# Cross-attention on one core: the first four context tiles of the next batch are turned in the scores' PSUM banks

### Which function is being tuned?

```python
def reference(x, ctx_1024, ...):             # x [8,128,512], ctx_1024 [8,2048,512]
    x = x + _L0_xattn_ref(_layernorm(x), ctx_1024, ctx_1024, ...)   # 16 heads of 64, over 2048 context rows
    x = x + _L0_attn_ref(_layernorm(x), ...)  # 8 heads, 20 rounds of row and column normalisation
    x = x + _L0_ffn_ref(_layernorm(x), ...)   # 8 experts, top 1
    return x

def _L0_xattn_ref(query, value, key, Wq, bq, Wk, bk, Wv, bv, Wo, bo):
    q = (einsum('btd,dhk->bthk', query, Wq) + bq) / sqrt(64)
    k = einsum('bsd,dhk->bshk', key, Wk) + bk
    v = einsum('bsd,dhk->bshk', value, Wv) + bv
    probs = softmax(einsum('bshk,bthk->bhts', k, q), axis=-1)
    attn = einsum('bhts,bshk->bthk', probs, v)
    return einsum('bthk,hkd->btd', attn, Wo) + bo
```

### What was edited?

At the steps k = 0 and k = 1 (m = 47 and 48) of a boundary the two context tiles no longer go through the two banks of `fills`. PE turns tile u (0 to 3) into bank u of `scores`, with both tiles of the step after `weigh` and `transpose`, just ahead of the step's own fill (`edge_fill`). It waits for the tile's load and for the exponential of bank u of head 12. ACT and DVE evict both tiles in one go, ahead of the step's own fill and after everything else of the step (`edge_hi`, `edge_lo`). The order numbers stay. The step's own fill at m = 47 now waits for the eviction of the fill of step 45, and at m = 48 for that of tile 1 (`fill_room`). The scores of head 13 (step 49) also wait for the eviction of tile 3. The steps k = 2 to 7 and the last batch are as before. The parts stand in the file's order: the helpers, PE's functions and PE's step, ACT's helper and its step, DVE's helper and its step.

```diff
+    def fill_room(m, last):
+        at_edge = {FIRST_CTX: fill_no(FIRST_CTX - 2), FIRST_CTX + 1: ctx_no(1)}
+        return at_edge[m] + 1 if not last and m in at_edge else fill_no(m, last) - 1
...
+            def edge_fill(b, u):
+                pe.wait_ge(ctx_in[u % NS], 16 * (ST // NS * (b + 1) + u // NS + 1))
+                pe.wait_ge(exped, 64 * b + 4 * (FIRST_CTX // 4 + 1) + u + 1)
+                for t in range(DT):
+                    last = nc.tensor.transpose(pS[:, 512 * u + P * t:512 * u + P * t + P], stage[:, u % NS, P * t:P * t + P], ident[:, :])
+                last.then_inc(filled, 1)
...
-            def fill(no, seq, i, j):
+            def fill(room, seq, i, j):
...
-                pe.wait_ge(fill_lo, no - 1)
+                pe.wait_ge(fill_lo, room)
...
+                if h == FIRST_CTX // 4 + 2 and not last:
+                    pe.wait_ge(fill_lo, PRO + PER * b + ctx_no(3) + 1)
...
-                            if turn:
+                            if turn and k >= 2:
                                 bank[0] = ctx_no(2 * k) % 2
                                 ctx_fill(PRO + PER * b + ctx_no(2 * k), b + 1, 2 * k)
...
-                            if turn:
+                            if turn and k >= 2:
                                 bank[0] = ctx_no(2 * k + 1) % 2
                                 ctx_fill(PRO + PER * b + ctx_no(2 * k + 1), b + 1, 2 * k + 1)
+                            if turn and k < 2:
+                                edge_fill(b, 2 * k)
+                                edge_fill(b, 2 * k + 1)
                             if more:
                                 bank[0] = fill_no(m) % 2
-                                fill(PRO + PER * b + fill_no(m, last), 4 * b + g + 1, i, j)
+                                fill(PRO + PER * b + fill_room(m, last), 4 * b + g + 1, i, j)
...
+            def edge_hi(no, u):
+                act.wait_ge(filled, no + 1)
+                nc.scalar.copy(ctx_hi[:, :, P * u:P * u + P],
+                               pS[:, 512 * u:512 * u + 512].rearrange("p (t s) -> p t s", t=DT)).then_inc(fill_hi, 1)
...
+                            if turn and k < 2:
+                                for u in (2 * k, 2 * k + 1):
+                                    edge_hi(PRO + PER * b + ctx_no(u), u)
...
+            def edge_lo(no, u):
+                dve.wait_ge(fill_hi, no + 1)
+                nc.vector.tensor_tensor(ctx_lo[:, :, P * u:P * u + P],
+                                        pS[:, 512 * u:512 * u + 512].rearrange("p (t s) -> p t s", t=DT),
+                                        ctx_hi[:, :, P * u:P * u + P].bitcast(F32), ALU.subtract).then_inc(fill_lo, 1)
...
+                            if turn and k < 2:
+                                for u in (2 * k, 2 * k + 1):
+                                    edge_lo(PRO + PER * b + ctx_no(u), u)
```

More of the change, by code:

```diff
@@ L387, in _ @@
                 bank[0] = m % 2
-                fill(ST + m, 0, m // 4, m % 4)
+                fill(ST + m - 1, 0, m // 4, m % 4)
             for b in range(batches - 1):
```

### What did one profiled run look like?

The page is one execution under the profiler, slowest core; times in us unless marked ns, Lnnn a source line. Parts: engine busy times, 40 slices in busy tenths (PEclk is TensorE's granted clock), DMA queues, the critical chain, the costliest instruction groups (busy, mean ns, idle before and its releaser), DMA issues. The chain is left out here.

```text
span 3247.2 us, 61883 instructions
## 1 busy us (share of the span) xinstructions
PE 3067.8 (94%) x25870; PEld 2681.5 (83%) x25870; DVE 1685.5 (52%) x2791; ACT 1446.7 (45%) x2978; POOL 116.0 (4%) x88
## 2 busy tenths in 40 slices
PE   6899999999999999999999999999979889989997
PEld 5788888888888888888888888888846689979997
DVE  5355655655565556556555655655533665540001
ACT  3355555555555555555555555555532430012111
POOL 0000000000000000000000000000040220100001
PEclk9799999999999999999999999999989855589998
DMA  7311221121122112112211211211170000118661
GB/s 311 111 51 39 75 65 43 39 76 58 39 75 65 45 44 74 54 39 75 65 45 46 76 49 39 75 52 46 33 190 1 17 34 0 58 73 301 249 229 61
DMA packets 234635, 252.87 MB, mean 78 GB/s; under 512 B 22301, under 2 KB 169917, under 8 KB 233908
## 3 DMA queue, kind: packets, MB, share of 16 engines
q1 hardware_dynamic: 232852, 241.46, 23.3%
q0 software_dynamic: 1280, 4.20, 0.4%
q10 hardware_dynamic: 288, 4.19, 0.3%
HBM read 215.09 MB, written 34.70 MB: 77 GB/s over the span
## 5 line engine op out<-in xcount | busy, mean ns | idle before, releaser
L272 PE MATMUL fills<-wv_group,ctxT_hi 128*128 128x256 f32 x4096 | 777.5, 285 | 1.3 <-DVE ctxT_lo L477 0.6
L280 PE MATMUL fills<-ctxT_hi,wk_pairs 128*128 128x512 f32 x2048 | 702.6, 404 | 0.6 <-DVE keys L492 0.6
L272 PEld LDWEIGHTS fills<-wv_group,ctxT_hi 128*128 128x128 f32 x4096 | 644.7, 189 | 23.9 <-issue 20.6
L492 DVE SCALAR_TENSOR_TENSOR keys<-fills,bk,keys 64x512 fp32r<-64x512 f32 x512 | 383.9, 750 | 406.0 <-ACT keys L409 402.3
L272 PE MATMUL fills<-wv_group,ctxT_lo 128*128 128x256 f32 x2048 | 572.1, 279 | 0.0
L409 ACT ACTIVATE keys<-fills,bk 64x512 fp32r<-64x512 f32 x512 | 349.9, 683 | 402.2 <-PE fills L280 399.0
L280 PEld LDWEIGHTS fills<-ctxT_hi,wk_pairs 128*128 128x128 f32 x2048 | 384.8, 188 | 102.2 <-issue 23.8
L280 PE MATMUL fills<-ctxT_lo,wk_pairs 128*128 128x512 f32 x1024 | 400.6, 391 | 0.0
L485 DVE TENSOR_TENSOR values<-fills,values 128x512 fp32r<-128x512 f32 x256 | 176.7, 690 | 416.7 <-ACT values L404 416.7
L272 PEld LDWEIGHTS fills<-wv_group,ctxT_lo 128*128 128x128 f32 x2048 | 386.7, 189 | 0.0
L529 DVE TENSOR_TENSOR probsT<-probsT_ps,probsT 128x512 fp32r<-128x512 f32 x504 | 348.3, 691 | 68.1 <-ACT probsT L441 59.5
(11 more groups left out here) (215 smaller groups left out, 3019.0 us busy)
## 6 DMA issues: line engine op xcount, KB each, us to landing
e_w<-in_L_ffn_W SPq DMA_DIRECT2D x64, 1024.0 KB, 8.8
ctx_stage<-in_ctx SPq DMA_DIRECT2D x128, 256.0 KB, 3.0
wv_group<-wv_split SPq DMA_DIRECT2D x64, 512.0 KB, 4.8
wk_pairs<-wk_split SPq DMA_DIRECT2D x128, 256.0 KB, 3.3
q<-q_split SPq DMA_DIRECT2D x256, 64.0 KB, 2.7
q_split<-p_qb SPq DMA_DIRECT2D x16, 512.0 KB, 3.7
o_parts<-o_half SPq DMA_DIRECT2D x128, 64.0 KB, 1.8
a_ua<-o_parts SPq DMA_DIRECT2D x32, 256.0 KB, 5.2
```

The costliest lines, as they stand in the source:

```text
L272: last = nc.tensor.matmul(pJ[:, bank[0], 256 * k:256 * k + 256], c[:, t, s:s + P], wv[:, w, t, :], start=t + n == 0, stop=t == DT - 1 and ...
L280: last = nc.tensor.matmul(pJ[:, bank[0], :], wk[:, p, w, t, :], c[:, t, 512 * j:512 * j + 512], start=t + n == 0, stop=t == DT - 1 and n == 2)
L492: last = nc.vector.scalar_tensor_tensor(out=keys[lo_rows(j), x, 512 * j:512 * j + 512], in0=pJ[DK * a:DK * a + DK, bk_, :], scalar=bk_sb[h ...
```

### How fast was the old version?

| | |
|---|---|
| three runs | 3251.17 us (median), 3250.95, 3255.56 |
| profiled execution | 3249.1 us, of which the span from first to last instruction is 3247.2 us |
| mean granted clock of TensorE | 0.941 of full speed |
| PE busy | 3067.8 us, 94% of the span |
| DVE, ACT busy | 1685.5 us (52%), 1446.7 us (45%) |

### Faster or slower?

Faster: a run takes 0.68% less time than it did.

The changed kernel takes 3230.27 us (median of 6 runs, 3225.34 to 3233.72) against 3251.91 before on the same chip: ratio 0.9932, 95% interval 0.9921 to 0.9942, so 21.6 us less. The forecast was 3229.4, so 21.8 less. The profiled execution takes 3231.4 us, its span is 3229.5. Lines move down in the new file: turning in `fills` is L267, in `scores` L276, the fills L285 and L293, `transpose` L337, `weigh` L350; on ACT `edge_hi` is L420, on DVE `edge_lo` is L509.

The account below looks back on a forecast made before the run. PE, busy 94%, was taken as the bound, gaining only where it waits at the seven boundaries. Tile 4 comes 3.12 us earlier, seven times: 3251.2 - 21.8 = 3229.4 us, range 3219 to 3242.

Parts of the forecast that it names:

- PE's own work: Stretch from step 47 to tile 4: PE's matmuls unchanged but reordered, 8.98 us of the old 13.61.
- Step 47: `weigh` 0.22 us late: Head of step 47: without tile 0's turning, `weigh` waits 0.22 us for DVE's probabilities of the step before.
- Step 48's waits: Step 48: banks 2 and 3 free 2.1 us ahead of need; values fill's wait for tile 1 met, 0.8 us spare.
- DVE's chain: Ahead of tile 4: reciprocal 4.31 us after step 47's keys fill, then tiles 2 and 3; PE waits 1.29 us.
- The costs taken as unchanged: Turning into and evicting from `scores` cost as elsewhere: turning 0.60 us, DVE eviction 0.69 us per tile.
- The sum: Tile 4 at 372.59 instead of 375.71: 3.12 us at each of seven boundaries, 21.8 us in all.
- Evictions in time: Rival: DVE's chain does not hold tile 4; stretch 9.20 us, gain 30.9 us, kernel 3220.3; chance 0.08.
- A longer chain: Rival: delays ahead of tiles 2 and 3 move tile 4 equally; 3236 at 1 us more, 3243 at 2; chance 0.13.
- The clock falls: Rival: PE's clock drops near 1.2 GHz at the new boundary; stretch 18.2 us, kernel 3283; chance 0.04.

Follow-up runs that it names:

- run 5: Changed kernel plus: tile 4 waits for its own bank alone, DVE evicts tiles 2 and 3 before the output's sums, tile 0 turned before step 47's `weigh`; 3221.34 us.
- run 1: Changed kernel, but tile 4 waits only for the last fill of its own bank instead of everything up to tile 3; 3222.56 us.
- run 2: Changed kernel, but the fills of steps 47 and 48 wait as before for everything up to the last but one fill; 3273.83 us.
- run 6: Changed kernel, but the fill of step 47 alone waits for tile 0 again, step 48 as changed; 3254.18 us.

### Why was the prediction right, point by point?

- **PE's own work, 8.98 us.** Where nothing holds PE (run 5) it measured 9.08 at the first boundary and 9.17 at the others, 0.1 to 0.2 more. In the changed kernel step 47, from `weigh` to the end of its fill, takes 4.65 us (362.14 to 366.79) where 4.50 was worked out: the change from transposes to turnings has 0.43 (362.72 to 363.15), not 0.36, and the pair 0.80, not 0.72.
- **Step 47: `weigh` 0.22 us late.** 361.92 to 362.14: 0.22. Run 5 covers it with tile 0's turning, and it goes.
- **Step 48's waits are met.** No wait is shown ahead of either turning or the values fill; the second subtraction ends at 365.97 + 1.29 = 367.26, 1.2 us ahead of the fill.
- **DVE's chain is late next.** Forecast 4.31 us from the end of step 47's fill to the end of the reciprocal; measured 366.79 to 371.10, 4.31. Tile 4 then came 0.12 us earlier than worked out, mostly since the first subtraction starts 0.08 before the reciprocal's end. Run 1 shows by taking it away that this wait alone held tile 4.
- **The costs taken as unchanged.** Evicting from `scores` takes DVE 1.27 to 1.29 us for two tiles, forecast 1.30; ACT 1.08 to 1.10, forecast 1.18.
- **The sum.** 3.12 us a boundary was forecast; 13.62 - 10.52 = 3.10 came, 21.7 us in all, and the medians moved by 21.6. The stretch was worked out as 10.49 and came to 10.52 because two errors cancel: step 47's own work 0.15 us longer, DVE's chain with the tiles 0.12 shorter. That, and the agreement of the medians to 0.2 us, is luck: the two profiled spans differ by 17.7.
- **The rivals.** Evictions in time: no, it took run 1 to have that, and it came to 3222.6 where 3220.3 was worked out. A longer chain: no. The clock falls: not here, 1.00 at all seven boundaries. But it was a real rival, for runs 2 and 6 have it, with longer stops than the old kernel's. The sentence from the Trainium skill ("TensorE: Matmul & The Clock Gate", "A second HAM failure mode: psum-queue depth-cycling") on a clock that falls back and forth does not fit the change itself, which goes round six banks at 1.00. In runs 2 and 6 the clock does fall and come back, with the same six banks, and with stops of 2.8 us where the change has none longer than 1.14: what these runs alter is the waits, and not the banks.

### What carries over to other kernels?

A counter that all buffers share makes a wait stronger than the buffer needs: "the last but one" names a neighbour that was put in between. New buffers are worth what the waits then name; with the old counts they can cost time (run 2: 23 us over before). After a wait is taken away, follow the consumer's queue to its next use: the price of the next wait could be read beforehand here, to some 0.1 us, from a sibling step without the work that was added.

### What did the runs show of the hardware?

The granted clock of PE stayed at 1.00 through the old kernel's two stops of 2.0 us at each of the seven boundaries (from the end of the transposes, 363.01 + 0.36 = 363.37, to the next turning at 365.38 in the earlier trace rows). With stops of 2.8 to 3.0 us ahead of the fill (run 2: turnings done by 361.79, next matmul at 364.55) it fell to 1.2 GHz for some 3.4 us: behind 7 of 14 such stops in run 2, three times the first of a boundary and four times the second, and behind 4 of 7 in run 6, so in about half of them either way. Just ahead of such a stop PE did only transposes (the turnings among them), so that from the end of `weigh` to the fill it is 4.0 us in run 2 (360.55 to 364.55), and 3.0 in the old kernel (363.01 to 366.01); these runs do not part the stop from that longer stretch. Which boundary the fall hits was not settled.
